# A mixture-of-experts block on one core: expert outputs stored in page order and gathered per token tile, pages opened in two portions, four row buffers

### Which function is being tuned?

```python
x = x + xattn(layernorm(x), ctx)          # 16 heads of 8, 77 keys, context width 96
h = layernorm(x)                          # (8192, 128)
scores = sigmoid(h @ gate_w.T)            # (8192, 64)
# best 4 of 8 expert groups, then the best 8 experts of those; weights normed to sum 2.5
rw = route(scores + gate_bias)
expert_out = [(silu(h @ Wg[e].T) * (h @ Wu[e].T)) @ Wd[e].T for e in range(64)]   # inner width 88
x = x + einsum('eth,te->th', expert_out, rw) + mlp(h, Sg, Su, Sd)
```

### Which lines change?

Pages are numbered in two portions, 448 for the first 12 groups of tiles and 192 for the last 4, 640 in all against 576, so there are 160 steps against 144. The experts wait for the first portion's scatters before the first load and for the second portion's before load 24. Rows lose their keys (128 words against 137). The scaled rows of a step are stored by one plain DMA, in page order, and GpSimd, after its 512 scatters, issues 512 gathers of 128 rows, 8 for each token tile, with the slots kept from the routing. Gathers of group g wait for the stores of 8(g+3) steps, from group 12 on of 8(g+5). VectorE adds one tile at a time at a fixed step. The normed rows have four buffers against two, and ScalarE waits for them in place of VectorE. The shared expert starts at iteration 3.

```diff
-PAGES = TOKENS * K // P + E
+PORTIONS = (12, 4)
+PORTION_PAGES = tuple(n * G * K + E for n in PORTIONS)
+PAGES = sum(PORTION_PAGES)
-RW = D + K + 1
+ROWS_RING = 4
+STEPS = BG
+SHARED_FROM = 3
...
+        BACK_STEP = [24 + (12 * (n + 1) + 4) // 5 + 2 for n in range(NT)]
...
+            def store_rows(j, q):                                     # SyncE
+                sp.wait_ge(d_by, j + 1)
+                sp.dma_start(expert_out[bass.ds(j * (G * P), G * P), :].rearrange("(u p) d -> p u d", p=P),
+                             ring_y[q % RING]).then_inc(s_yst[q % RING], 16)
...
+            load_table(0, 0, PORTION_PAGES[0])
+            sp.wait_ge(a_res, NT)
+            for r in range(ROWS_RING):
+                sp.wait_ge(s_scat[r], 16 * G * K * PORTIONS[0] // ROWS_RING)
+            expert_loads(0, shared=False)
+            with sp.Fori(1, SHARED_FROM) as i:
+                expert_loads(i, shared=False)
+            load_table(1, PORTION_PAGES[0], PAGES)
...
-            def send(j, r):                                           # GpSimd
-                pool.wait_ge(d_by, j + 1)
-                for u in range(G):
-                    nc.gpsimd.indirect_dma_start(
-                        out=expert_out, out_offset=bass.IndirectOffsetOnAxis(ap=idx_ring[r][:, u:u + 1], axis=0),
-                        in_=ring_y[r][:, u, :], in_offset=None, bounds_check=TOKENS * K - 1,
-                        oob_is_err=False).then_inc(s_ysc[r], 16)
+            def gather(g, steps):
+                for r in range(RING):
+                    pool.wait_ge(s_yst[r], 16 * steps // RING)
+                for u in range(G):
+                    wait(pool, d_fin, G * g + u - (G - 1))
+                    for k in range(K):
+                        nc.gpsimd.indirect_dma_start(
+                            out=back_ring[u][:, k * D:(k + 1) * D], out_offset=None, in_=expert_out[0:steps * G * P, :],
+                            in_offset=bass.IndirectOffsetOnAxis(ap=slots[:, g, u, k:k + 1], axis=0)
+                        ).then_inc(s_back[u], 16)
+            for g in range(NG):
+                scatter(g, g + 3 if g < PORTIONS[0] else g + 5)
+            for g in range(NG):
+                gather(g, 8 * (g + 3 if g < PORTIONS[0] else g + 5))
...
-                wait(dve, s_scat[p], 16 * G * K * before)             # VectorE, route_norm
-                v.tensor_copy(rows[p][:, :, D + K], tok8[:, bass.ds(g * G, G)])
+                wait(act, s_scat[r], 16 * G * K * (g // ROWS_RING))   # ScalarE, rows_normed
...
-                places(j, 2 * i + q // RING, q)                       # VectorE, expert step: 3 operations
+            for j in range(STEPS):
+                expert_step(j)
+                for n in range(NT):
+                    if BACK_STEP[n] == j:
+                        combine(n)
...
+            pe.wait_ge(d_room, NG)                                    # TensorE, before the experts
+            pe.wait_ge(a_res, NT)
```

More of the change, by code:

```diff
@@ L53 @@
 RING = 4
-RW = D + K + 1
 CLEAR = G * P * K
 CLEARS = XROWS // CLEAR
-AHEAD = CLEARS - NG
+ROWS_RING = 4
+STEPS = BG
+ITERS = STEPS // 8
+SHARED_FROM = 3
 ZR = 4
@@ L132, in moe_block @@
         at[0] = 0
-        rin = [carve(G * RW).rearrange("p (u w) -> p u w", w=RW) for _ in range(RING)]
+        rin = [carve(G * D).rearrange("p (u w) -> p u w", w=D) for _ in range(RING)]
         ring_y = [carve(G * D).rearrange("p (u d) -> p u d", d=D) for _ in range(RING)]
@@ L159, in moe_block @@
         rden = sb("rden", [P, P])
-        rows = [sb(f"rows{i}", [P, G, RW]) for i in range(2)]
-        slots = [sb(f"slots{i}", [P, G, K], I32) for i in range(2)]
+        rows = [sb(f"rows{i}", [P, G, D]) for i in range(ROWS_RING)]
+        slots = sb("slots", [P, NG, G, K], I32)
+        places = sb("places", [P, G, K])
         route_space = sb("route_space", [P, 8 * G * E])
@@ L192, in moe_block @@
         t_exp_i = sb("t_exp_i", [P, TC], I32)
[L193 to L197, removed]
+        back_ring = [space[:, i * K * D:(i + 1) * K * D] for space in (back_arena, route_space) for i in range(2)]
         banks = ctx.enter_context(nc.psum_tensor("banks", [P, 8, 512], F32))
@@ L218, in moe_block @@
         s_ctx = [sem(f"s_ctx{i}") for i in range(2)]
-        s_scat = [sem(f"s_scat{i}") for i in range(2)]
+        s_scat = [sem(f"s_scat{i}") for i in range(ROWS_RING)]
         s_clear = [sem(f"s_clear{i}") for i in range(2)]
@@ L225, in moe_block @@
         s_rin = [sem(f"s_rin{r}") for r in range(RING)]
-        s_ysc = [sem(f"s_ysc{r}") for r in range(RING)]
-        s_back = [sem(f"s_back{r}") for r in range(2)]
+        s_yst = [sem(f"s_yst{r}") for r in range(RING)]
+        s_back = [sem(f"s_back{r}") for r in range(G)]
         s_out = sem("s_out")
@@ L340, in clear @@
                              zeros[:, :, :].rearrange("p a w -> p (a w)").rearrange("p (c w) -> p c w", c=1).to_broadcast(
-                                 [P, CLEAR // (P * ZR), ZR * RW])).then_inc(s_clear[p], 16)
-            sp.wait_ge(s_zero, 2)
+                                 [P, CLEAR // (P * ZR), ZR * D])).then_inc(s_clear[p], 16)
+            sp.wait_ge(s_zero, 1)
             clear(0, 0, 0)
@@ L362, in _, with load_table, load_shared @@
                 clear(n, n % 2, n // 2)
-            def load_table():
-                sp.wait_ge(d_tab, 1)
+            def load_table(n, first, last):
+                sp.wait_ge(d_tab, n + 1)
+                wait(sp, s_tab, 16 * n)
                 sp.dma_start(page_words.rearrange("c p -> p c"), t_exp_i[:, :], allow_slow_non_contiguous=True
                              ).then_inc(s_tabw, 16)
-                sp.wait_ge(s_tabw, 16)
-                sp.dma_start(tile_exp[0:1, :],
-                             page_words.rearrange("c p -> (c p)").rearrange("(a n) -> a n", a=1)[:, 0:PAGES]
+                sp.wait_ge(s_tabw, 16 * n + 16)
+                sp.dma_start(tile_exp[0:1, first:last],
+                             page_words.rearrange("c p -> (c p)").rearrange("(a n) -> a n", a=1)[:, first:last]
                              ).then_inc(s_tab, 16)
-            def load_shared(i):
-                wait(sp, p_shgu, 2 * i)
-                sp.dma_start(sh_x[:, :], normed_t[bass.ds(i * P, P), :]).then_inc(s_shx, 16)
+            def load_shared(g):
+                wait(sp, p_shgu, 2 * g)
+                sp.dma_start(sh_x[:, :], normed_t[bass.ds(g * P, P), :]).then_inc(s_shx, 16)
             def load_rows(j, q):
                 if not (isinstance(j, int) and j < RING):
-                    sp.wait_ge(d_by, j - (RING - 1))
                     sp.wait_ge(p_bx, j - (RING - 1))
@@ L386, in load_rows @@
                              ).then_inc(s_rin[q % RING], 16)
[L388 to L395, removed]
+            def store_rows(j, q):
+                sp.wait_ge(d_by, j + 1)
+                sp.dma_start(expert_out[bass.ds(j * (G * P), G * P), :].rearrange("(u p) d -> p u d", p=P),
+                             ring_y[q % RING]).then_inc(s_yst[q % RING], 16)
@@ L397, in expert_loads @@
+            def expert_loads(i, shared=True):
                 if shared:
-                    load_shared(i)
+                    load_shared(i - SHARED_FROM)
                 for q in range(8):
                     load_rows(8 * i + q, q)
[L401 to L405, removed]
@@ L407, in _ @@
-            load_table()
-            sp.wait_ge(s_norm, 16 * NG)
[L409 to L416, removed]
-                expert_loads(i)
-            for i in range(NG, BG // 8):
-                expert_loads(i, shared=False)
@@ L420, in _ @@
[L420 to L424, removed]
+                    if not isinstance(i, int) or 8 * i + q >= 5:
+                        store_rows(8 * i + q - 5, q + 3)
+            load_table(0, 0, PORTION_PAGES[0])
+            sp.wait_ge(a_res, NT)
+            for r in range(ROWS_RING):
+                sp.wait_ge(s_scat[r], 16 * G * K * PORTIONS[0] // ROWS_RING)
@@ new lines, in _ @@
+            expert_loads(0, shared=False)
+            with sp.Fori(1, SHARED_FROM) as i:
+                expert_loads(i, shared=False)
+            load_table(1, PORTION_PAGES[0], PAGES)
+            sp.wait_ge(s_norm, 16 * NG)
+            for r in range(ROWS_RING):
+                sp.wait_ge(s_scat[r], 16 * G * K * NG // ROWS_RING)
+            expert_loads(SHARED_FROM)
+            with sp.Fori(SHARED_FROM + 1, SHARED_FROM + NG) as i:
+                expert_loads(i)
+            expert_loads(ITERS - 1, shared=False)
@@ L426, in _ @@
+            for j in range(STEPS - 5, STEPS):
+                store_rows(j, j)
+            sp.wait_ge(s_out, 16 * (NG + 1))
         @block.gpsimd
@@ L459, in _, with scatter @@
             pool.wait_ge(s_vpad, 2)
-            nc.gpsimd.memset(zeros[:, :, 0:D + K], 0.0).then_inc(s_zero, 1)
-            nc.gpsimd.memset(zeros[:, :, D + K:RW], FAR).then_inc(s_zero, 1)
-            pool.wait_ge(s_zero, 2)
```

(222 more changed lines are left out.)

13 lines of the change are left out of this document (4 added, 9 removed).

### What does the profiler show before the change?

The page is one execution under the profiler, slowest core; times in us unless marked ns, Lnnn a source line. Parts: engine busy times, 40 slices in busy tenths (PEclk is TensorE's granted clock), DMA queues, the critical chain, the costliest instruction groups (busy, mean ns, idle before and its releaser), DMA issues.

```text
span 1542.9 us, 36092 instructions
## 1 busy us (share of the span) xinstructions
PE 1188.6 (77%) x11872; PEld 929.2 (60%) x11873; DVE 953.4 (62%) x3039; ACT 629.8 (41%) x1326; POOL 1074.5 (70%) x1112
## 2 busy tenths in 40 slices
PE   6988898888888888720198888788888878888770
PEld 3656666666666666510177666666766666676660
DVE  5468778867777777652055446666666566665553
ACT  4656656656556565310033333333333233333330
POOL 1026777777777777777567777777777777777774
PEclk9999999999999899855599999999999999999895
DMA  9953333333333452123234455555455555555432
GB/s 307 240 139 116 126 125 125 126 125 126 124 126 125 136 170 63 64 63 55 76 106 115 114 163 176 168 170 164 150 150 151 171 170 169 173 172 158 150 118 68
DMA packets 155502, 213.46 MB, mean 138 GB/s; under 512 B 23711, under 2 KB 109096, under 8 KB 150943
## 3 DMA queue, kind: packets, MB, share of 16 engines
q1 hardware_dynamic: 109160, 133.71, 28.8%
q0 software_dynamic: 34816, 69.57, 14.2%
q10 hardware_dynamic: 11414, 8.67, 1.8%
HBM read 93.57 MB, written 122.46 MB: 140 GB/s over the span
## 4 chain that ended last, share of the span: by engine, by line
PE 29%; POOL 20%; DVE 17%; issue 16%; DMA 8%; ACT 6%; DVEq 4%; POOLq 1%; SPq 0%; ACTq 0%
POOL routed_rows L475 15%; PE banks L1328 8%; DMA expert_out<-arena,idx_ring 6%; POOL expert_out L490 6%; DVEq L716 3%; PE banks L1157 3%; PE banks L1177 3%; PE banks L1193 2%; DVE arena L1045 2%; DVE arena L1047 2%; PE banks L1348 2%; DVE arena L1073 2%; PE banks L1338 2%; PE banks L1137 2%; PE banks L1363 2%
## 5 line engine op out<-in xcount | busy, mean ns | idle before, releaser
L490 POOL DMA_INDIRECT expert_out<-arena,idx_ring x576 | 575.1, 998 | 193.4 <-issue 162.5
L475 POOL DMA_INDIRECT routed_rows<-rows,slots x512 | 493.8, 965 | 252.4 <-issue 152.0
L1328 PE MATMUL banks<-wall,arena 128*128 x1152 | 234.2, 351 | 28.3 <-issue 14.2
L1328 PEld LDWEIGHTS banks<-wall,arena 128*128 128x128 f32 x1152 | 192.4, 207 | 63.5 <-issue 63.1
L566 ACT ACTIVATE arena<-banks 77x512 f32<-77x512 f32 x256 | 137.9, 588 | 190.9 <-PE banks L1177 186.3
L663 ACT ACTIVATE arena<-banks 128x512 f32<-128x512 f32 x144 | 86.0, 597 | 285.1 <-PE banks L1319 285.1
L1045 DVE TENSOR_TENSOR arena<-arena,banks 128x352 f32<-128x352 f32 x144 | 74.9, 520 | 178.6 <-ACT arena L669 178.0
L1348 PE MATMUL banks<-ident,arena 128*88 128x128 f32 x576 | 94.9, 289 | 101.7 <-DVE arena L1047 101.7
L1338 PE MATMUL banks<-wall,arena 88*128 x1152 | 163.6, 288 | 0.8 <-ACT arena L676 0.8
L1338 PEld LDWEIGHTS banks<-wall,arena 88*128 88x128 f32 x1152 | 159.0, 206 | 1.4 <-issue 1.2
L778 DVE TENSOR_REDUCE row_min<-banks 128x8 f32<-128x616 f32 x128 | 101.7, 794 | 86.3 <-PE banks L1157 84.1
(11 more groups left out here) (171 smaller groups left out, 1776.5 us busy)
## 6 DMA issues: line engine op xcount, KB each, us to landing
routed_rows<-zeros SPq DMA_DIRECT2D x18, 2192.0 KB, 11.0
arena<-routed_rows SPq DMA_DIRECT2D x144, 274.0 KB
arena<-expert_out SPq DMA_DIRECT2D x16, 1024.0 KB
route_space<-expert_out SPq DMA_DIRECT2D x16, 1024.0 KB
expert_out<-arena,idx_ring POOLq DMA_INDIRECT x576
routed_rows<-rows,slots POOLq DMA_INDIRECT x512
normed_t<-xn_t ACTq DMA_DIRECT2D x16, 256.0 KB
arena<-normed_t SPq DMA_DIRECT2D x16, 256.0 KB
```

The costliest lines, as they stand in the source:

```text
L475: nc.gpsimd.indirect_dma_start(out=routed_rows, out_offset=bass.IndirectOffsetOnAxis(ap=slots[p][:, u, k:k + 1], axis=0), in_=rows[p][:, u ...
L490: nc.gpsimd.indirect_dma_start(out=expert_out, out_offset=bass.IndirectOffsetOnAxis(ap=idx_ring[r][:, u:u + 1], axis=0), in_=ring_y[r][:, ...
L1328: last = mm(banks[:, u // 2, (u % 2) * WGU:(u % 2 + 1) * WGU], b_xt[:, u * P:(u + 1) * P], wflat[:, bass.ds(ex[u], WST)][:, 0:WGU], start= ...
```

### What were the times without the change?

| what | value |
|---|---|
| time, median of 3 runs | 1541.22 us (1540.0 to 1544.1) |
| time of the profiled execution | 1544.59 us, span 1542.9 us |
| busy PE, DVE, ACT, POOL | 1188.6, 953.4, 629.8, 1074.5 us |
| window 640 to 760 us: PE, POOL busy, granted clock | 21.96 us, 90.65 us, 0.56 |
| window 1000 to 1041 us: PE, DVE, POOL busy, granted clock | 33.81, 25.24, 31.55 us, 0.96 |
| VectorE waiting for the scatters of expert rows, 800 to 1480 us | 128.9 us |
| end of the last send's issue in the chain of waits | 1526.37 us |

### What happened to the run time?

Run time went down by 4.4%.

The kernel took 1473.03 us (1471.97 to 1475.36, 4 runs) against 1541.51 us before, a ratio of 0.956 (95% interval 0.954 to 0.957). The profiled execution's span, from its first instruction to its last, is 1470.9 us against 1542.9 us, 72.0 us less.

What follows compares the result with a forecast made beforehand. GpSimd's indirect DMAs were taken to bound the kernel: step 24 at 795 us, step 136 at 1313, its stores 4, four gather groups of 41 ending at 1481, about 7 more: 1488 us, range 1460 to 1518.

Steps and rivals of the forecast that it cites:

- the path: Whole kernel: GpSimd's indirect DMAs bound it and still set the end, after some waiting; 1488 us.
- the pace of 5.1 us: Expert stage before the change: four GpSimd sends a step set the pace; the change takes them out, plain steps 3.8 us.
- the first gather of group 12: GpSimd's gathers: group 12 waits for step 136, at 1313 us, and its stores, 4 us.
- the 8.9 us that VectorE waited: Routing's end: without this wait the last slots come at about 693 us in place of 702.
- the first step near 698 us: Expert stage's start: experts begin once attention and routing are done, after last slots at about 693 us.
- Step 24: Early expert steps: step 24 ends near 698 + 6 + 24 x 3.8 = 795 us.
- The steps from there to step 136: Expert steps: 14 lots of eight at 37 us each, shared expert and VectorE's adding included, reaching step 136 at 1313.
- the four groups behind it: Last gathers on GpSimd: four groups of 41 us end at 1481; landing, one adding and last store about 7 us.
- A gather: GpSimd's cost for each indirect DMA: about 0.97 us and 0.30 us of issue, 1.27 us; 32 a group take 41 us.
- The list of waits: GpSimd's gathers: groups 0 to 11 run back to back to about 1290; group 12 waits for step 136 and stores.
- The way to the other side: Strongest counter-case: gathers cost GpSimd 1.4 us in place of 1.27, steps also delayed, about 1550 us; slower given 0.05.

### Why was the prediction nearly right?

**The main cause.** The kernel was put at 1488 us and took 1473.0 us: the path was right, and one term was mis-sized. The change gains 72 us of span because the experts begin 100 us earlier, on the first portion of pages, while GpSimd still issues the scatters of the rest. With only that start put back behind the last scatter, the kernel takes 1564.9 us, 23 us slower than before the change. Storing in page order and gathering showed no gain of its own: with one portion, 144 steps and a late start it takes 1564.2 us.

**Where the gain of shorter steps went.** The prediction said that sends leaving the steps lift the pace of 5.1 us. The pace is gone: in the run with one portion and a late start, which has no sends and no places for VectorE to compute, 144 steps take 653 us from the first scaling to the last, against 733 us before, 80 us less. But a send could start right behind the scaling of the first step, while the first gather must wait until 24 steps are stored. GpSimd's work thus begins 104 us after the first step's scaling, not 2 us, and takes 512 x 1.25 = 640 us plus 42 us of waits. Behind the last step 138 us are left in place of 34. That is 104 us lost for 80 us won, at nearly the same first step (772.1 against 775.7 us): 3.6 + 80.1 - 104.4 = 20.7 us slower, the difference of the two spans. The 64 DMAs fewer (512 gathers against 576 sends, about 82 us of GpSimd) are in that sum already.

**Why the early start pays nearly in full.** GpSimd would have had nothing to do while the first 24 steps run. With the early start it does the last scatters in that time; its idle time between last scatter and first gather is 15.4 us against 117.8 us with one portion and a late start. From the first step to the end the gathering kernels need 789 to 796 us, whatever the start and whether they have 144 or 160 steps; the kernel before needed 767 us. So the end moves with the first step: put back by 97 us, it took the end along by 92 us.

**What sets the end.** The prediction had the first gather of group 12 wait for the stores of step 136, with four groups of gathers behind it. That is what the traces show. In all four kernels of 160 steps step 136 is scaled 615 to 620 us behind the first step, that gather starts 4 us later, having waited for its stores, and the end comes 170 to 171 us behind the gather's start. So the end is tied to the first step (us):

| kernel | first gather of group 12 | its wait for stores | from there to the end |
|---|---|---|---|
| after the change | 1299.47 | 4.5 | 171.4 |
| late start alone | 1392.48 | 3.7 | 170.6 |
| two row buffers in place of four | 1335.55 | 4.5 | 171.1 |
| adding every 2.25 steps in place of 2.4 | 1298.49 | 33.3 | 170.0 |
| one portion, 144 steps, late start | 1396.82 | none | 166.8 |

The kernel of 144 steps is held by something else: there the same gather needs the stores of 120 steps, the last of them scaled at 1321.0 us, and does not wait for them. GpSimd's own list, begun late, ends that kernel. That 160 steps and 144 steps with a late start take the same time, 1564.9 and 1564.2 us, is a coincidence of two limits that lie close together, and doesn't show that 16 added steps are free.

**The four buffers.** The prediction gave them the 8.9 us that VectorE waited before the last slots, and put the first step near 698 us. That term was mis-sized: with two buffers put back alone the kernel took 1508.4 us in place of 1473.0, and the last slots came at 704 us in place of 664, so they are worth 35 us at the end and 40 us at the start. VectorE's wait was only the last of many along the routing. The trace before already held 22.6 us of such waits, 8 of them, on VectorE's copy into the rows; with two buffers put back ScalarE waited 61.3 us for them, in 11 waits, and how these add up to 40 us is not to be read from a single row. The buffers pay only together with the early start: with four of them but a late start, the first step comes at 772 us, where it was before the change.

**The sum.** Step 24 was put at 795 us and came at 770, by the buffers. The steps from there to step 136 were put at 518 us and took 525.5. The gathers of group 12 were put at 1317 us and began at 1299.5, 17.5 us early, and that is the most of the 15 us by which 1488 us was too late; the four groups behind it were put at 164 us and took 165.5. A gather was put at 1.27 us and took 1.25. The list of waits was short of one: 36 us for the places of the adding. That this hardly mattered is in part luck. All but 5 us of it lay ahead of group 12, which had to wait for step 136 in any case; with the adding moved forward alone, those waits went, GpSimd waited 33.3 us for step 136 in their place, and the kernel took 1469.0 us in place of 1473.0.

**The way to the other side** was that a gather costs GpSimd more than a scatter. It doesn't: 0.95 to 0.96 us against 0.96 us in the same trace.

**TensorE's clock** does not explain what the early start gains. The late start leaves TensorE idle again and the mean granted clock of that run is 0.928 against 0.956, yet during its steps the granted clock is 1.00, the upper of its two levels, as after the change, and they take 719 us from first to last against 723 us. Before the change it was 0.94 from 780 to 1500 us; how much of the 80 us of shorter steps that makes was not separated.

**What stays open.** Whether the sends by GpSimd, kept inside the steps, would have done better with the early start was not tried. The run with one portion kept the places of the adding that were laid out for 160 steps, and GpSimd waited 31 us for the adding there. Without these waits it would end near 1564 - 31 = 1533 us by estimate, a little faster than the kernel before; that page order and gathers cannot gain by themselves is thus not shown. The effects of the shorter rows and of the shared expert's later start were not isolated. By the rows a still earlier start would hardly pay, though none was tried: TensorE already waits 2.05 us for load 24, which SyncE issues once the last scatters have landed, and step 24 comes 95 us behind the first step against 91 us with the late start. The 15.4 us that GpSimd idles before its first gather are no further loss: that gather begins 4.0 us behind the scaling of step 24, as it does with the late start.

### What carries over to other kernels?

When one engine serves two stages with lists of work, ask when each list can begin: work taken out of the steps and put behind them shortens the steps and lengthens the end. Here the second list could begin only 24 steps late, and the change paid only because those steps were run under the first list. Count the idle time of that engine between its lists before counting operations saved, find the one wait in the second list that ends last (here the one for step 136), and count what feeds the earlier start (here buffers) with all its waits, not with the last one.

### What did the runs show of the hardware?

An indirect DMA of 128 rows of 512 bytes holds GpSimd for nearly the same time in either direction: in the kernel after, a median of 0.944 us for a gather from HBM and 0.958 us for a scatter to it, each with 0.30 us of issue.

The last gather's record begins at 1464.00 us and takes 0.94 us, but the adding that needs it begins at 1466.55, and the chain of waits has 2.53 us of DMA from 1464.00 on. The Trainium skill, page "Perfetto Trace Analysis", section "DMA Instruction — SWDGE (GPSIMD)", says that the recorded end of such an instruction is that of writing its descriptors, and not that of the data's movement; the trace agrees, with 1.6 us between the two.
